# Projection products gathered into one step, and 32-latent scores for the first 16 tiles

## The diff under test

Two things are changed. The six products of a projection piece are issued in the second of its two steps, and none in the first. For tiles 0 to 15, whose tokens see at most 32 latents, the latent scores, the softmax, the transposes and the product with the values are done for 32 latents and not for 64; for this, a second form of the pooled values (four latent copies of 32 instead of two of 64) is made ahead of the steps.

```diff
+            NH = NL // 2
+            pool4 = sa("pool4", [P, KD, 4, NH])
+            gvh = sa("gvh", [P, 2, 4 * HD])
+            qrow = sa("qrow", [P, 4])
+            seen = lambda t: NH if 2 * t + 2 <= NH else NL
...
+                    ch.link(G.memset(qrow[:], 1.0))
+                    ch.link(G.affine_select(out=qrow[:], in_=qrow[:], ...))
+                    G.affine_select(out=qrow[:], in_=qrow[:], ...)
...
+                            for k in range(KD):
+                                last_ = T.matmul(bank[7][:, 384:384 + P], pool4[:, k, :, :].rearrange("p a n -> p (a n)"),
+                                                 wraw[:, k, 3 * D + 2 * P:3 * D + 3 * P], start=(k == 0), stop=(k == KD - 1))
...
                             if u < 0:
-                                lat = lmask[:, NL - 2 - 2 * t:][:, 0:NL]
-                                T.matmul(bank[0][:].rearrange("p (h n) -> p h n", h=GH), ident_b[:],
-                                         lat....broadcast_to([P, GH, NL]), start=True, stop=False)
-                                T.matmul(bank[0][:], gqt[:, b, P * i:P * i + P], gkbd[:].rearrange("p h n -> p (h n)"),
+                                nl = seen(t)
+                                lat = lmask[:, NL - 2 - 2 * t:][:, 0:nl]
+                                dst = bank[0][:, 0:GH * nl].rearrange("p (h n) -> p h n", h=GH)
+                                T.matmul(dst, ident_b[:],
+                                         lat....broadcast_to([P, GH, nl]), start=True, stop=False)
+                                T.matmul(dst, gqt[:, b, P * i:P * i + P], gkbd[:, :, 0:nl],
                                          start=False, stop=True).then_inc(m["s_ps"], 1)
...
-                            for c in range(4):
+                            for c in range(4 if unit(n)[1] >= 0 else GH * seen(unit(n)[0]) // P):
                                 last_ = T.transpose(bank[4][:, P * c:P * c + P], pr[:, P * c:P * c + P], ident[:])
...
-                        if p is not None:
-                            if p == 0:
-                                pe.wait_ge(m["x_lo"], 2 * ps + part + 1)
-                            if part == 0:
-                                (wait for the piece before to be taken from bank 5)
-                            last_ = project(p, bank[5], (part,))
-                            if part == KD - 1:
-                                last_.then_inc(m["proj_ps"], 1)
-                            elif p == NPC - 1:
-                                last_.then_inc(m["half"], 1)
+                        if p is not None and part == KD - 1:
+                            (wait for the piece before to be taken from bank 5)
+                            for part in range(KD):
+                                if p == 0:
+                                    pe.wait_ge(m["x_lo"], 2 * ps + part + 1)
+                                last_ = project(p, bank[5], (part,))
+                                if part == 0 and p == NPC - 1:
+                                    last_.then_inc(m["half"], 1)
+                            last_.then_inc(m["proj_ps"], 1)
...
-                                for c in range(4):
-                                    last_ = T.matmul(bank[7][32 * c:32 * c + 32, 0:P], gvp[:, c, :], pt1[n % 2][:, P * c:P * c + P], ...)
+                                if seen(t) == NL:
+                                    (the same four)
+                                else:
+                                    for c in range(2):
+                                        last_ = T.matmul(bank[7][64 * c:64 * c + 64, 0:P], gvh[:, c, :], pt1[n % 2][:, P * c:P * c + P], ...)
...
+                    for a_ in range(4):
+                        ins = V.tensor_scalar(pool4[:, :, a_, :], pool_t[:, :, 0, 0:NH], NL / S, None, ALU.mult)
+                    ch.link(ins)
...
+                    for a_ in range(4):
+                        ins = V.tensor_scalar(gvh[:, :, HD * a_:HD * a_ + HD], bank[7][:, 384:384 + P]...[:, :, a_, :],
+                                              qrow[:, a_:a_ + 1], None, ALU.mult)
```

More of the change, by code:

```diff
@@ L349, in _ @@
                     g.wait_ge(m["early"], 1)
+                    ch.link(G.memset(qrow[:], 1.0))
+                    ch.link(G.affine_select(out=qrow[:], in_=qrow[:], compare_op=ALU.is_ge, fill=0.0, base=0,
+                                            pattern=[[-NH, 4]], channel_multiplier=1))
+                    G.affine_select(out=qrow[:], in_=qrow[:], compare_op=ALU.is_ge, fill=0.0, base=NH - 1,
+                                    pattern=[[NH, 4]], channel_multiplier=-1)
                     G.memset(ones[:], 1.0)
@@ L417, in scale @@
                         if unit(k)[1] < 0:
-                            pv_, f_ = prob[k % 4].rearrange("p a b -> p (a b)").rearrange("p (h n) -> p h n", h=GH), fs[k % 4][:, 0:GH]
+                            pv_, f_ = prob[k % 4].rearrange("p a b -> p (a b)")[:, 0:GH * seen(unit(k)[0])].rearrange("p (h n) -> p h n", h=GH), fs[k % 4][:, 0:GH]
                         else:
@@ L589, in step @@
                             if u < 0:
-                                lat = lmask[:, NL - 2 - 2 * t:][:, 0:NL]
-                                T.matmul(bank[0][:].rearrange("p (h n) -> p h n", h=GH), ident_b[:],
-                                         lat.rearrange("p (o n) -> p o n", o=1).broadcast_to([P, GH, NL]), start=True, stop=False)
-                                T.matmul(bank[0][:], gqt[:, b, P * i:P * i + P], gkbd[:].rearrange("p h n -> p (h n)"),
+                                nl = seen(t)
+                                lat = lmask[:, NL - 2 - 2 * t:][:, 0:nl]
+                                dst = bank[0][:, 0:GH * nl].rearrange("p (h n) -> p h n", h=GH)
+                                T.matmul(dst, ident_b[:],
+                                         lat.rearrange("p (o n) -> p o n", o=1).broadcast_to([P, GH, nl]), start=True, stop=False)
+                                T.matmul(dst, gqt[:, b, P * i:P * i + P], gkbd[:, :, 0:nl],
                                          start=False, stop=True).then_inc(m["s_ps"], 1)
@@ L636, in step @@
                         ps, p, part = piece(k)
-                        if p is not None:
-                            if p == 0:
-                                pe.wait_ge(m["x_lo"], 2 * ps + part + 1)
-                            if part == 0:
[L641 to L645, removed]
-                            last_ = project(p, bank[5], (part,))
-                            if part == KD - 1:
-                                last_.then_inc(m["proj_ps"], 1)
-                            elif p == NPC - 1:
-                                last_.then_inc(m["half"], 1)
+                        if p is not None and part == KD - 1:
+                            s1, p1_ = (ps, p - 1) if p else (ps - 1, NPC - 1)
+                            if p1_ in PA:
+                                pe.wait_ge(m["proj_a"], len(PA) * s1 + pa_before(p1_) + 1)
+                            else:
+                                pe.wait_ge(m["proj_d"], (NPC - len(PA)) * s1 + pd_before(p1_) + 1)
+                            for part in range(KD):
[5 more added lines that the diff above has]
+                            last_.then_inc(m["proj_ps"], 1)
                         n = k - LP
@@ L661, in step @@
                                     pe.wait_ge(m["rt_rd"], 1)
-                                for c in range(4):
-                                    last_ = T.matmul(bank[7][32 * c:32 * c + 32, 0:P], gvp[:, c, :], pt1[n % 2][:, P * c:P * c + P],
-                                                     start=True, stop=True)
+                                if seen(t) == NL:
+                                    for c in range(4):
+                                        last_ = T.matmul(bank[7][32 * c:32 * c + 32, 0:P], gvp[:, c, :], pt1[n % 2][:, P * c:P * c + P],
+                                                         start=True, stop=True)
+                                else:
+                                    for c in range(2):
+                                        last_ = T.matmul(bank[7][64 * c:64 * c + 64, 0:P], gvh[:, c, :], pt1[n % 2][:, P * c:P * c + P],
+                                                         start=True, stop=True)
                             else:
@@ L787, in _ @@
                                               pmask[:, b:b + 1], None, ALU.mult)
+                    for a_ in range(4):
+                        ins = V.tensor_scalar(gvh[:, :, HD * a_:HD * a_ + HD], bank[7][:, 384:384 + P].rearrange("p (c a d) -> p c a d", a=4, d=HD)[:, :, a_, :],
+                                              qrow[:, a_:a_ + 1], None, ALU.mult)
                     ins.then_inc(m["gk_done"], 1)
@@ L888, in step @@
                             if u < 0:
-                                src = bank[0][:].rearrange("p (h n) -> p h n", h=GH)
+                                nl = seen(t)
```

(13 more changed lines are left out.)

## What the kernel has to compute

```python
GQ = (x @ wgq).reshape(Bx, Sx, 8, 16).transpose(0, 2, 1, 3)
GK = pool_to_latents(x @ wgk)...            # 64 latents, 8 heads of 16
GV = pool_to_latents(x @ wgv)...
lsc = einsum('bhsd,bhnd->bhsn', GQ, GK) / sqrt(16)
lmask = arange(64)[None, :] <= (arange(Sx) // 64)[:, None]
lp = softmax(where(lmask, lsc, -inf))
rem = einsum('bhsn,bhnd->bhsd', lp, GV) ... @ r_out_w
out = sigmoid(Q . gate_l) * local + sigmoid(Q . gate_r) * rem
return out @ w_out
```

## The kernel as it stood

| what | value |
|---|---|
| median of 3 runs | 1144.68 us (1139.03 to 1146.05) |
| the profiled execution's own time | 1145.64 us |
| its span | 1143.9 us |
| TensorE busy, 280 to 330 us | 47.07 of 50.00 us |
| ScalarE busy, 280 to 330 us | 43.36 of 50.00 us |
| VectorE busy, 280 to 330 us | 35.31 of 50.00 us |
| GpSimd busy, 280 to 330 us | 23.50 of 50.00 us |
| granted clock of TensorE, 180 to 430 us | 1.00 |
| local score reads by VectorE (L896), 140 to 500 us | 444, that is 16 to a tile |

### Profiler output for the unedited kernel

The page is one execution under the profiler, slowest core; times in us unless marked ns, Lnnn a source line. Parts: engine busy times, 40 slices in busy tenths (PEclk is TensorE's granted clock), DMA queues, the critical chain, the costliest instruction groups (busy, mean ns, idle before and its releaser), DMA issues. The chain is left out here.

```text
span 1143.9 us, 28077 instructions
## 1 busy us (share of the span) xinstructions
PE 1073.4 (94%) x9732; PEld 870.6 (76%) x9733; DVE 610.2 (53%) x2174; ACT 556.3 (49%) x1751; POOL 446.0 (39%) x382
## 2 busy tenths in 40 slices
PE   4977999999999999879999999999998999999998
PEld 4955666666666665458888888888887888888887
DVE  6657777676777767823333333333342445444444
ACT  2445978888888988732222222222232323332322
POOL 8022788444544545937064342715511110011110
PEclk9988999999999999879999999999998999999999
DMA  8453334000010103132230403133001111111110
GB/s 264 159 185 111 102 110 122 14 24 16 16 30 2 30 9 106 38 137 76 93 135 30 138 28 138 54 111 138 28 19 46 56 34 40 37 55 55 55 37 19
DMA packets 53613, 82.78 MB, mean 72 GB/s; under 512 B 6032, under 2 KB 43024, under 8 KB 53264
## 3 DMA queue, kind: packets, MB, share of 16 engines
q1 hardware_dynamic: 39696, 43.80, 12.4%
q0 software_dynamic: 9600, 33.56, 8.5%
q10 hardware_dynamic: 4224, 4.19, 1.1%
HBM read 48.51 MB, written 26.74 MB: 66 GB/s over the span
## 5 line engine op out<-in xcount | busy, mean ns | idle before, releaser
L1168 PE MATMUL bank<-weights,fxh 128*128 x608 | 168.1, 399 | 1.3 <-DVE fxl L1220 1.2
L1324 PE MATMUL bank<-exh,weights 128*128 128x512 f32 x512 | 160.1, 394 | 2.8 <-PEq L1056 2.8
L896 DVE CUSTOM_DVE_ANT_0 wraw<-bank,mask 128x128 f32<-128x128 f32 x512 | 118.6, 287 | 43.5 <-PE bank L600 21.6
L1168 PEld LDWEIGHTS bank<-weights,fxh 128*128 128x128 f32 x608 | 112.5, 190 | 23.4 <-issue 1.9
L1306 POOL DMA_INDIRECT gat<-yg_rows,slot x32 | 30.4, 950 | 245.6 <-DVE acc L1386 204.3
L1225 DVE TENSOR_TENSOR hs<-sl,bank 128x512 f32<-128x512 f32 x76 | 52.2, 687 | 137.1 <-ACT sl L1092 137.0
L987 ACT COPY xts<-bank 128x512 f32<-128x512 f32 x160 | 93.5, 584 | 53.4 <-PE bank L611 51.4
L422 POOL TENSOR_TENSOR prob<-prob,fs 128x512 f32<-128x512 f32 x80 | 83.5, 1044 | 86.8 <-DVE fs L918 75.3
L422 POOL TENSOR_TENSOR wraw<-wraw,fs 128x512 f32<-128x512 f32 x80 | 83.4, 1043 | 87.1 <-DVE fs L918 73.4
L1092 ACT ACTIVATE sl<-bank 128x512 f32<-128x512 f32 x76 | 45.5, 599 | 146.8 <-PE bank L1168 146.8
L1187 PE MATMUL bank<-weights,hth 128*128 x608 | 113.6, 288 | 2.2 <-DVE htl L1232 2.2
(11 more groups left out here) (221 smaller groups left out, 2355.8 us busy)
## 6 DMA issues: line engine op xcount, KB each, us to landing
st<-in_w_t POOLq DMA_DIRECT2D x21, 1024.0 KB, 8.4
vs<-v SPq DMA_DIRECT2D x64, 96.0 KB, 2.2
xg_rows<-zrow SPq DMA_DIRECT2D x1, 4864.0 KB, 18.3
xin<-xg_rows SPq DMA_DIRECT2D x38, 128.0 KB, 2.1
yg_rows<-ysb SPq DMA_DIRECT2D x38, 128.0 KB, 1.7
acc<-in_x SPq DMA_DIRECT2D x8, 512.0 KB, 5.0
xn_rows<-xn_t ACTq DMA_DIRECT2D x8, 512.0 KB, 3.5
xn_cols<-xnt SPq DMA_DIRECT2D x1, 4096.0 KB, 11.9
```

The costliest lines, as they stand in the source:

```text
L896: ins = V.tensor_tensor_reduce(sub[k % 2][:, c, :], bank[c][:, 0:P], mask[:, 0 if t == 0 else 1, :], -HD ** -0.5, 3.0e38, ALU.add, ALU.min ...
L1168: last_ = T.matmul(bank[2 * q + ab][:], st_[:, k, :], wt[:, bass.ds(par, 1), k, ab, 512 * q:512 * q + 512].rearrange("p o f -> p (o f)"), ...
L1324: last_ = T.matmul(bank[2 * (c % 2) + ab][:], wt[:, B0, k, ab, P * c:P * c + P], xs[:, k, :], start=(n == 0), stop=(n == 3 * KD - 1))
```

## Measured

Run time went down by 1.0%.

| kernel | device time | ratio to before, 95% interval |
|---|---|---|
| before | 1142.27 us (median of 4, 1139.03 to 1146.05) | |
| changed | 1130.97 us (median of 4, 1130.03 to 1131.32) | 0.9895 (0.9871 to 0.9918) |

The change saves 11.3 us, 1.05%, with an interval from 0.8 to 1.3%. The profiled execution has a span of 1129.5 us, against 1143.9 before, so the two traces lie about 14 us apart, which is more than the medians do. One run of a kernel of the experiments took 1695 us at a mean granted clock of 0.57 and is left out of the ratios.

A forecast was written before the change was run, and what follows sets the result against it. The prediction took TensorE's order of work and its exchange with VectorE to set the attention steps' pace. From 1144.7 us, minus 14 (latents), minus 5 (gathering), plus 1 (preparation), it forecast about 1127 us, range 1113 to 1140.

The forecast's parts named there:

- one of its two steps: Attention steps: narrower latents for 16 tiles, forecast to save 14 us, and gathered projection products, forecast to save 5 us net.
- 14 + 5 - 1: Whole kernel: 14 us saved in latent steps, 5 us by gathering projection products, about 1 us lost to added preparation.
- 0.9 us a tile: Latent steps of 16 tiles: half the columns shorten products and VectorE reads, saving 0.9 us a tile, 14 us in all.
- 1.1 us on the path: Latent step: two products lose about 0.5 us and two VectorE reads about 0.3 us each, 1.1 us together.
- less work for ScalarE came free: Latent steps at half the columns: less work for ScalarE and GpSimd was counted as free, with no size given.
- The failed step: Projection pieces: gathering six products removes 9.4 us of idle time waiting on bank 5, counted as 5 us net gain.
- empty steps: Steps without projection: VectorE's exchange allows no less than 1.79 us against TensorE's 1.2 us, losing part of the gathering gain.
- the two halves: Attention steps: the latent half was forecast to save 14 us, the projection half 5 us net.
- The preparation: Added preparation for narrow latents: two products and eight small VectorE operations, costing about 1 us.
- The other side: Full steps starve VectorE and ScalarE; 63 step pairs grow 0.3 us each, 19 us, giving 1150 us; slower had chance 0.07.

## Afterwards

### Why the prediction came near and one of its two steps was wrong

The prediction said 1127 us, with a range of 1113 to 1140, and the median is 1130.97. The direction and the range hold. The gain was smaller than forecast: the sum named 14 + 5 - 1 = 18 us, and 11.3 us were measured (13.2 us against the median of 13 later runs of the kernel before, 1144.16 us). That the total came within 4 us is in part luck, since the prediction started from 1144.7 us and the kernel before has a median of 1142.27 in the comparison. Over 1% is not settled either: 1.05%, with an interval from 0.8 to 1.3%.

**The main cause: the latent steps of the first 16 tiles, which work on 32 latents and not on 64.** The prediction put 0.9 us a tile, 14 us in all, on the path of two products, maximum, subtraction and next scores. With the narrow latents alone, and the projection products as they were, the attention stretch is 412.91 - 399.98 = 12.9 us shorter, 0.81 us a tile, and the kernel takes 1128.23 us, ratio 0.9874 (0.9836 to 0.9913). The mechanism was right. A group of four tiles is 20 steps, and its latent steps are 1, 6, 11 and 16; in brackets the projection products in the step, fourth group:

| kernel | step 1 | step 6 | step 11 | step 16 |
|---|---|---|---|---|
| before | 2.90 (0) | 2.90 (3) | 2.90 (3) | 2.89 (3) |
| narrow latents alone | 1.83 (0) | 2.15 (3) | 2.14 (3) | 2.88 (3) |
| changed | 1.83 (0) | 1.83 (0) | 2.85 (6) | 1.83 (0) |
| changed, but one piece (piece 4) in two halves | 1.83 (0) | 1.83 (0) | 2.15 (3) | 1.83 (0) |

Where nothing else is in the step, it falls by 1.07 us, as the prediction's 1.1 us on the path has it. Where TensorE has other work behind the scores it falls by 0.75 us, and the prediction had 0.7. Two things it had not: three products that wait 0.77 us for ScalarE to empty bank 5, the one buffer of the projections, keep step 16 at 2.88 us; and the step after the first latent step grows by 0.73 us, since its transposes then wait 0.68 us for ScalarE. So less work for ScalarE came free, but ScalarE was the next limit. The second to fourth group gain 2.7, 2.7 and 2.2 us, 0.6 us a tile; the first group, whose steps are irregular, gains 5.9 us, 1.5 us a tile. The prediction's 0.9 came near the mean over the four groups, which is luck; why the first group gains so much stays open.

**The failed step: gathering the six products counted as a gain of 5 us.** Alone it gives none: 1145.02 us, ratio 1.000 (0.998 to 1.002), and the attention stretch is 2.2 us longer. The prediction took the 9.4 us of idle time ahead of the projection products as time to be won (7.4 of them are put down to ScalarE), and took off some of it for empty steps. Those 9.4 us did vanish; but the idle time ahead of the local scores, where TensorE waits for VectorE to read the latent scores, grew from 9.6 to 19.5 us, by about the same amount. Two things lay behind this. Idle time of TensorE costs nothing as long as VectorE's exchange sets the length of the step. And in a latent step of 64 latents, where that exchange takes 2.90 us, three projection products had been free; gathered, they are either absent from such a step, and are paid for elsewhere, or six at once, and the step grows to 3.38 us. With this one piece of nine put back into two halves a group takes 50.35 us and not 50.72, which is 0.37 us of the 0.5 us that a group loses.

**What the prediction did not see: the two halves act on each other.** Over the seven groups with projection pieces gathering alone costs 2.3 us (366.6 to 368.9 us); on top of the narrow latents it gains 0.3 us (353.4 to 353.1 us). In the second to fourth group it wins 0.6 to 1.0 us each, since the wait for bank 5 shows there once the latent step is short: the pair of steps 16 and 17 grows by 0.39 us through gathering with 64 latents, and shrinks by 0.56 us with 32. In the groups with 64 latents it loses 0.3 to 0.5 us each, in the first 0.7 us. And with all pieces gathered but the one whose six products fall into step 11, the seven groups take 349.4 us, 4.0 us less than with narrow latents alone (one trace of each). So a gain close to the prediction's 5 us was there, beside narrow latents and without that one piece. For the changed kernel its terms were 14 + 5 for what measured 13.3 and 0.3 us in these groups.

**The preparation, put at 1 us, is not settled.** In the trace the first scores start at 73.82 us and not at 72.67, but with the same preparation and the narrow latents alone they start at 72.66 us. Every kernel with gathering and preparation had 73.8 to 74.0, and gathering alone 72.97; one profile of each does not tell a cost of 1 us from the scatter of the first stage.

**The other side did not come.** The fear was that each pair of an empty step and a full one, with six products, grows by 0.3 us, which gives 1150 us. With gathering alone the loss was 0.5 us a group of nine pairs, 0.05 us a pair. The pairs changed by between -0.75 and +0.71 us, and nearly cancel.

**What is behind the attention stretch belongs to no half.** From the last scores to the end it is 658.3 us before and 655.3 after, 650.9 with narrow latents alone. The code there is the same. What differs is the granted clock, above all in the 40 us after the last scores, in which TensorE has idle time in every one of these traces. Stretches of 40 us of the kernel before, the changed one and the one with narrow latents alone (start and end, length, busy us and count for TensorE, its weight loads, VectorE, ScalarE and GpSimd, then granted clock, DMA share, GB/s):

```profile
485.58:525.58 40.00, 32.62 (x219) 24.69 (x220) 12.65 (x31) 12.88 (x36) 17.22 (x14) 0.79 0.30 106
```

```profile
474.27:514.27 40.00, 32.36 (x226) 25.00 (x227) 12.83 (x31) 13.46 (x37) 22.03 (x14) 0.87 0.30 106
```

```profile
472.64:512.64 40.00, 32.49 (x243) 25.60 (x244) 13.66 (x33) 14.25 (x39) 20.86 (x14) 0.96 0.30 106
```

The clock there, 0.79, 0.87 and 0.96 of full speed, is a mixture of its two levels of 1.2 and 2.4 GHz; the more of the lower one, the fewer matmuls in 40 us (219, 226, 243) and the later the end. The other three kernels fit in: 0.79 and 658.2 us with all but one piece gathered, 0.91 and 655.6 us with gathering alone, 0.91 and 653.2 us with only the value pieces gathered. The runs of the kernel before go the same way: the fastest of 13, 1138.07 us, had the highest mean clock, 0.986, and the slowest, 1146.23 us, the lowest, 0.974. So two kernels of nearly the same attention stretch can differ by several us in their total. No experiment here held this clock fixed. In the pair of traces 3.0 us of about 14 are behind the stretch. But the three of the 13 runs with a mean clock of 0.981 or 0.982, within the changed kernel's 0.979 to 0.983, took 1142.42 to 1143.64 us, 11 us and more above its 1130.03 to 1131.32 us, which speaks against the clock as the source of the gain.

### What to carry to other kernels

In a software pipeline, price each step by the longer of its own engine's work and the exchange it must wait for; work moved into a step that has no room for it lengthens that step (three products more took a latent step from 2.90 to 3.38 us, and one that TensorE itself limits from 2.15 to 2.85 us), and idle time ahead of one instruction often only moves to the next. Before gathering work into every second step, look at which step each gathered piece lands in: here one of nine made most of the net loss, and with that piece left as it was gathering gained 4 us beside the narrow latents. When two changes meet in the same step, measure each alone and both together, since shortening one path may bring out a wait that lay under it.

### What the runs showed of the hardware

- Halving the columns does not halve the time, and the fixed part differs by engine: from 512 to 256 columns VectorE's subtraction went from 692 to 425 ns, GpSimd's scaling from 1043 to about 620 ns, ScalarE's copy from 583 to 366 ns, the two score products from 1.02 to 0.59 us.
- Back-to-back projection products of 512 columns start 0.22 to 0.24 us apart in one step (at 355.63, 355.85, 356.08, 356.32 and 356.56 us), although each is listed with 0.39 to 0.48 us. The Trainium skill, "TensorE: Matmul & The Clock Gate", section "Wait — 56ns, not 53.3ns?", gives N ÷ 2.4 GHz and about 2.5 ns from start to start, 215.7 ns for 512 columns; the trace agrees in the closest pairs, 0.22 us. By their listed durations the six products of the gathered step add up to 2.45 us; from the start of the first (355.31) to the start of what follows them (356.88) it is 1.57 us.
